# Row scales of a graph network's neighbour sums read from PSUM instead of SBUF

## The edit

`p_top` is a PSUM tile of 2 x 512 columns, used by the count building of the first passes, by two groups of transposes in aggregate 54, and by the feature products from aggregate 72 on. Its last 25 columns take a copy of `row_scale` in the first aggregate of the second and of the third pass. The scalings of the tiles 27 to 49, and 52 to 72 without 55, read the scales there; all others read `row_scale`.

```diff
     p_b = [p_top[:, 0:D], p_top[:, D:2 * D]]
+    p_scale = p_top[:, 2 * D - TILES:2 * D]
...
                 if part == 0:
                     dve.wait_ge(s_a[k % 3], loads_of(k, 3))
+                scales = p_scale if scales_in_psum(k) else row_scale[k // TILES % 2]
                 dve.tensor_tensor(a_tile[k % 3][:, lo:hi, :], a_tile[k % 3][:, lo:hi, :],
-                                  row_scale[k // TILES % 2][0:TN, lo:hi].unsqueeze(2).broadcast_to([TN, hi - lo, TN]), ALU.mult).then_inc(s_as, 1)
+                                  scales[0:TN, lo:hi].unsqueeze(2).broadcast_to([TN, hi - lo, TN]), ALU.mult).then_inc(s_as, 1)
+
+            def scales_in_psum(k):
+
+                return k > TILES and k % TILES > 1 and k not in (55, AGGS - 2, AGGS - 1)
+
+            def copy_scales(ps):
+                ch.link(dve.tensor_copy(p_scale[0:TN, :], row_scale[ps % 2][0:TN, :]))
...
                 if first_tile(k):
                     scale(k, 2)
                     scale(k + 1, 1)
+                    if ps:
+                        copy_scales(ps)
```

## The program it belongs to

```python
def _L0_gnn_ref(x, Ws_self, Ws_neigh, bs, src, dst):
    deg = segment_sum(ones, dst, n)
    inv_deg = (1.0 / clip(deg, 1.0))[:, None]
    h = x                                   # 3125 nodes x 512
    for l in range(3):
        neigh = segment_sum(h[src], dst, n) * inv_deg     # 53125 edges
        h = h @ Ws_self[l] + neigh @ Ws_neigh[l] + bs[l]
        if l != 2:
            h = relu(h)
    return h

x = layernorm(x + _L0_gnn_ref(x, ...))
x = layernorm(x + _L1_gnn_ref(x, ...))      # per-edge messages from msg_table rows, summed by node
```

## Baseline

| | |
|---|---|
| time, median of 3 runs | 2074.28 us (2063.36 to 2081.26) |
| the profiled execution's own time | 2075.32 us |
| its span in the profile | 2073.5 us |
| TensorE matmul busy | 1908.6 us (92%) |
| VectorE busy | 1268.2 us (61%) |
| GpSimd busy | 1097.0 us (53%) |
| scaling of counts (L1590), VectorE | 256.5 us in 84 instructions |
| scatter to `by_src` (L841), GpSimd | 480.6 us in 416 |
| early gathers (L871), GpSimd | 196.4 us in 156 |

### Profiler output for the unedited kernel

How to read it: one execution, slowest core, us unless ns; L and a number is a source line. 1 busy time by engine, 2 the same in 40 slices (tenths; PEclk the granted TensorE clock), 3 DMA queues, 4 the chain that set the end, 5 groups by cost and what they waited for, 6 DMA issues and landing times. The chain is left out here.

```text
span 2073.5 us, 23637 instructions
## 1 busy us (share of the span) xinstructions
PE 1908.6 (92%) x8451; PEld 1213.5 (59%) x8451; DVE 1268.2 (61%) x1837; ACT 590.8 (28%) x1380; POOL 1097.0 (53%) x1030
## 2 busy tenths in 40 slices
PE   7999999999999999999999989999976878878886
PEld 3455465555554555555555556666655767766675
DVE  5999998699633333333333345544436868777786
ACT  1466532000000000000000001011136756666674
POOL 4500000000488878888788606888866666656560
PEclk9999999999999999999999999999968988999998
DMA  4365553222233243323233245655432333332331
GB/s 142 98 208 175 198 170 129 96 89 89 87 93 101 78 116 106 101 92 95 76 95 90 64 165 165 202 186 192 158 102 73 81 82 103 85 88 80 98 89 28
DMA packets 127605, 236.72 MB, mean 114 GB/s; under 512 B 28533, under 2 KB 71135, under 8 KB 127484
## 3 DMA queue, kind: packets, MB, share of 16 engines
q1 hardware_dynamic: 93452, 179.50, 27.1%
q0 software_dynamic: 34032, 55.66, 9.9%
HBM read 159.94 MB, written 75.11 MB: 113 GB/s over the span
## 5 line engine op out<-in xcount | busy, mean ns | idle before, releaser
L1142 PE MATMUL low<-table,abuf 125*125 125x512 f16 x3750 | 847.3, 381 | 4.4 <-DVE abuf L1590 4.4
L1142 PEld LDWEIGHTS low<-table,abuf 125*125 125x125 bf16 x3750 | 507.0, 137 | 301.3 <-issue 30.6
L978 PE MATMUL mid<-wbuf,h_t 128*125 128x512 f32 x1200 | 558.5, 603 | 11.3 <-DVE st_out L1636 6.1
L841 POOL DMA_INDIRECT by_src<-scat_row,sort x416 | 480.6, 1155 | 126.1 <-issue 120.8
L846 POOL DMA_INDIRECT table<-msg_table,wbuf x294 | 316.1, 1075 | 183.4 <-issue 92.7
L978 PEld LDWEIGHTS mid<-wbuf,h_t 128*125 128x125 f32 x1200 | 214.4, 189 | 224.0 <-issue 203.1
L1176 PE MATMUL low<-table,wbuf 128*125 128x256 f32 x900 | 249.9, 436 | 97.1 <-ACT table L1375 73.9
L1643 DVE SCALAR_TENSOR_TENSOR y<-low,inv_deg,st_in 125x512 f32<-125x512 f32 x75 | 56.3, 750 | 363.5 <-issue 158.0
L1176 PEld LDWEIGHTS low<-table,wbuf 128*125 128x125 f32 x900 | 191.1, 218 | 144.2 <-issue 66.2
L1590 DVE TENSOR_TENSOR abuf<-abuf,row_scale 125x3125 bf16<-125x3125 bf16 (+3 forms) x84 | 256.5, 3059 | 1.5 <-DMA abuf<-adj 1.5
L833 POOL TENSOR_TENSOR scat_row<-scat_row 128x64 f32<-128x64 f32 x26 | 14.2, 545 | 458.5 <-DVE sort L1759 457.9
(11 more groups left out here) (217 smaller groups left out, 1654.0 us busy)
## 6 DMA issues: line engine op xcount, KB each, us to landing
abuf<-adj SPq DMA_DIRECT2D x75, 781.2 KB
adj<-table SPq DMA_DIRECT2D x25, 781.2 KB, 4.4
states<-st_out SPq DMA_DIRECT2D x75, 256.0 KB
st_in<-states SPq DMA_DIRECT2D x75, 256.0 KB
early_rows<-sort POOLq DMA_DIRECT2D x30, 320.0 KB
table<-early_rows SPq DMA_DIRECT2D x25, 384.0 KB
by_src<-scat_row,sort POOLq DMA_INDIRECT x416
by_src<-blank SPq DMA_DIRECT2D x25, 252.0 KB, 3.3
```

The lines of the kernel that those rows point to most:

```text
L841: pool.indirect_dma_start(out=by_src, out_offset=bass.IndirectOffsetOnAxis(ap=place_i[:, k * PIECE + j:k * PIECE + j + 1], axis=0), in_=sc ...
L978: last = pe.matmul(to[0:TN, :], h_t[i % 2][:, k, :], weights[l % 2][:, a, k, :], start=k == 0, stop=k == KC - 1)
L1142: last = pe.matmul(p_agg[k % 2][0:TN, :], a_tile[k % 3][:, a, :], table[ps % 2][0:TN, a, h, :], start=a == 0 and h == 0, stop=a == TILES - ...
```

## A guess before measuring

The prediction took TensorE to set the pace where the change acts. It took 4 us at the change of stage and 2 us over the passes from 2074, giving 2068 us, between 2051 and 2082.

## Measured

| | before | after |
|---|---|---|
| time, median of 10 runs | 2074.82 us | 2532.68 us |
| range of the runs | 2063.36 to 2081.26 | 2522.62 to 2543.66 |
| ratio | | 1.22, 95% interval 1.2169 to 1.2231 |
| span of the profiled execution | 2073.5 us | 2540.6 us |

The account below looks back on a forecast made before the run.

Parts of the forecast that it names:

- TensorE sets the pace: Second and third pass: TensorE busy 99.75 and 100.00 of 100 us, VectorE 36.30 and 50.67, so VectorE has slack.
- the scalings keep their length: The 43 moved VectorE scalings were taken to stay near 3.15 to 3.4 us, costing nothing inside VectorE's slack.
- The two copies: Two instructions added by the change, forecast at some 0.2 us.
- A scaling with two SBUF inputs holds back GpSimd's DMAs: Each such VectorE scaling seemed to hold GpSimd's issue of DMAs for about 2.3 us.
- PSUM frees them: Scales in PSUM may end the hold, saving GpSimd 53 us in the second pass and 39 us in the third.
- the scatter from which the hold was taken: Scatter begun at 699.14 us during a scaling; it took 3.27 us, the next 0.99.
- Little of it reaches the end: Of GpSimd's saved time, only 4 us at the change of stage and 2 us over the passes shorten the kernel.
- a longer wait behind the scatters: Second pass: GpSimd already waits 13.8 us for TensorE's last product, so the gain there becomes wait.
- emptier queues: Early gathers ending 39 us sooner leave DMA queues emptier at the change of stage, counted as 4 us.
- The way in which it might have ended slower: Third pass: denser gathers delay loads of counts about 1 us in each of 20 tiles, about 2096 us; over 1% slower 0.06.

## Looking back

### Why the prediction was wrong

**The main cause.** The kernel became 22% slower because the change took away the waits that VectorE's scaling had forced on GpSimd. With GpSimd issuing indirect DMAs every 1.26 us with hardly a break, TensorE was held up: it issued single matmuls 1 to 3 us apart, and the semaphores that it increments reached the engines that wait for them up to 86 us late. Three aggregates (neighbour sums of one tile of nodes, 50 matmuls each) of the second pass took 404.9 us instead of 55.5. With about 2 us of memsets after every 8 of GpSimd's scatters and ahead of every second group of 5 early gathers, and nothing else altered, the changed kernel took 2047.07 us against 2049.43 for the kernel before.

**TensorE sets the pace, and the scalings keep their length.** Right where GpSimd was idle. A scaling with its scales in PSUM took 3402 ns, against 3405 ns from SBUF. And 20 of them, run between 1140 and 1530 us with GpSimd idle, left TensorE at 374.94 of 380 us busy (1140 to 1520 us). The two copies took 0.18 us each, as forecast.

**A scaling with two SBUF inputs holds back GpSimd's DMAs, and PSUM frees them.** Right, and near in size: 53 and 39 us were forecast for scatters and gathers, and GpSimd's busy time in them fell by 54.3 us (480.6 to 426.3) and 45.6 us (196.4 to 150.8). One reading was not exact: the scatter from which the hold was taken did not end as the scaling did but 0.83 us after it (702.41 against 701.58), nearly a free scatter's 0.97 us later, which fits a hold from its start until the scaling's end. The Trainium skill, SBUF — State Buffer, section "Who interferes with whom", states that a VectorE instruction with two SBUF inputs contends with a GpSimd instruction that reads SBUF, and that one with at most one SBUF input, outside its 2-port modes, does not. The trace agrees: an indirect DMA beside the scaling took 3.27 us before, and 0.95 to 0.96 us after.

**Little of it reaches the end.** This is the step that failed. The prediction took GpSimd's saved time as harmless: it would turn into a longer wait behind the scatters (it did, 13.8 to 399.8 us) and emptier queues, worth 6 us. It put at nothing what GpSimd's faster issue does to TensorE while it lasts, and gave no reason for that in the second pass. The waits were not lost time but a brake: with 247 scatters in 380 us TensorE worked through 20 aggregates, with 272 through two.

**The way in which it might have ended slower.** The prediction saw that denser issue could hurt, but put it in the third pass, through the DMA engines' bandwidth and the loads of counts, at 22 us (its own term, 1 us in each of 20 tiles, gives 20). The third pass did lose 123 us, and the second, which it had thought safe, 349. Bandwidth was not the cause: the DMA engines were busy 0.10 to 0.13 of the time in the worst stretch, and 0.40 in a slowed stretch of the third pass (1600 to 1700 us), where the kernel before had them at 0.58 (1300 to 1400 us) and TensorE fully busy.

**Was there a sign before?** A weak one. In the kernel before, from the last matmul of an aggregate to VectorE's `y` passed up to 3.9 us while GpSimd scattered, and aggregates took 17.0 to 21.0 us; in the changed kernel, once the scatters were over, they took 18.1 us and the lag was 0.04. With the memsets in GpSimd's program it was 0.04 during the scatters too. So some of the coupling was there already in the kernel before.

**What the experiments separate.** That the PSUM read is not the cause was shown by leaving the second pass's scalings out altogether, with no scales in PSUM: 2407.9 us in one run, 2049.43 before on that chip, with the same stall. That the pause itself is what protects was shown from both sides: VectorE instructions with two SBUF inputs added behind the PSUM scalings gave 2107.06 us, GpSimd's own memsets 2047.07. That the rate matters and not a long gap was shown by 0.28 us of memset ahead of each scatter and early gather, 2073.44 us beside 2084.04 of before; pauses of 2 us only every 32 scatters gave 2466.95 on the same chip (one run of each).

**What stays open.** Which part of the chip is overrun, and why it is TensorE that suffers. From 740 to 1140 us the semaphores that VectorE and ScalarE increment reached the engines waiting for them within 0.1 us, and those of TensorE 8.6 to 85.6 us late, counted from the recorded ends of its matmuls; whether the increment is late or the matmul really ends late, the trace does not tell. A slow fetch of TensorE's instructions would fit its single matmuls. Of the DMA packets that the profile marks as instructions in the larger of two such queues there was one from 760 to 1140 us (12 before), and it took 1.15 us where those of before took 0.93 to 1.49, so its transfer was not slow; whether it was asked for late is not known. Nor was it tried whether the kind of the DMA or its number of rows moves the limit.

### What to carry to other kernels

Before a change speeds up an engine off the critical path, look at what that engine sends out, not only at what it computes: an engine that issues many small indirect DMAs can be slowed by its neighbours to everyone's gain. If such a change makes things worse, count the issues per microsecond before and after, look whether the other engines slow down together while the DMA engines are idle, and then find the one whose signals come late: here VectorE and ScalarE answered each other within 0.1 us and waited only for TensorE. Scales in PSUM are a sound way to free GpSimd, but here they have to come with a pacing of its DMAs, and even so (2047.07 against 2049.43 us) they gained nothing measurable: in that run VectorE waited 24.12 us once for the list that follows the later-ending scatters.

### What the hardware showed that was not expected

- A narrow limit: with 232 to 247 indirect scatters of 128 rows in 380 us the other engines ran at full pace (20 or 21 loads of counts), with 270 to 272 at a tenth to a fifth of it (2 to 4).
- The delay is TensorE's: SyncE and VectorE were released at 865.25 and 865.26 us by a matmul that had begun at 779.05 us, and TensorE issued matmuls of one running aggregate 1 to 3 us apart, while waits on signals of VectorE and ScalarE ended within 0.1 us.
- It ends with the scatters: from aggregate 30 on each took 18.1 us.
- VectorE's read of 25 scales from PSUM, each repeated 125 times, costs the same as from SBUF: 3402 against 3405 ns.
